# TensorE's hardware loop over the recurrence: a body of four chunks in place of two

## The edit

The loop takes 14 rounds of four chunks in place of 28 rounds of two. Chunks, their order, buffers and waits are the same. Only TensorE calls this function.

```diff
                 for c in range(4):
                     body(c, c % 2)
-                with eng.Fori(2, NC // 2 - 2) as pair:
-                    c = pair * 2
-                    body(c, 0)
-                    body(c + 1, 1)
+                with eng.Fori(1, NC // 4 - 1) as four:
+                    for k in range(4):
+                        body(four * 4 + k, k % 2)
                 for c in range(NC - 4, NC):
                     body(c, c % 2)
```

## What the kernel has to compute

```python
def step(carry, inp):
    W1c, b1c = carry
    xq, xk, xv, et = inp
    Z1 = xk @ W1c + b1c
    grad = _ln_l2_bwd(Z1, xv - xk, g, bb)
    Attn1 = jnp.tril(xq @ xk.swapaxes(-1, -2))
    b1_bar = b1c - jnp.tril(et) @ grad
    Z1_bar = xq @ W1c - et * Attn1 @ grad + b1_bar
    last_eta = et[..., -1, :, None]
    W1n = W1c - (last_eta * xk).swapaxes(-1, -2) @ grad
    b1n = b1c - (last_eta * grad).sum(-2, keepdims=True)
    return ((W1n, b1n), xq + _ln(Z1_bar, g, bb, EPS_IN))
```

## The kernel as it stood

| | |
|---|---|
| median of 3 runs | 648.5 us (646.54 to 652.31) |
| the profiled execution | 648.8 us, span 647.0 us |
| TensorE matmuls (PE) | 518.0 us busy, 80%, x12222 |
| TensorE weight loads (PEld) | 366.8 us busy, 57%, x12222 |
| DVE | 466.6 us busy, 72% |
| ACT, POOL | 368.8 us (57%), 342.6 us (53%) |
| recurrence | from about 167 us to about 491 us of the span |
| granted TensorE clock in the recurrence | 0.50 |

### One profiled run, no edit

The page is one execution under the profiler, slowest core; times in us unless marked ns, Lnnn a source line. Parts: engine busy times, 40 slices in busy tenths (PEclk is TensorE's granted clock), DMA queues, the critical chain, the costliest instruction groups (busy, mean ns, idle before and its releaser), DMA issues. The chain is left out here.

```text
span 647.0 us, 29616 instructions
## 1 busy us (share of the span) xinstructions
PE 518.0 (80%) x12222; PEld 366.8 (57%) x12222; DVE 466.6 (72%) x1436; ACT 368.8 (57%) x1173; POOL 342.6 (53%) x596
## 2 busy tenths in 40 slices
PE   0399999896458888888888888888786799769996
PEld 0144444343447787787777777777674344355552
DVE  6466888887547888888888888888884457527441
ACT  0344443322436777777777788877674386353432
POOL 1258888766325555555555555555653475402223
PEclk9999999989555555555555555555556899969998
DMA  9101111111840000000000000000005100000112
GB/s 343 70 0 42 41 37 38 41 33 34 178 102 4 1 1 1 1 1 1 1 0 1 1 1 1 0 2 1 0 4 216 65 1 2 0 1 33 67 59 105
DMA packets 9991, 24.68 MB, mean 38 GB/s; under 512 B 1973, under 2 KB 2638, under 8 KB 9678
## 3 DMA queue, kind: packets, MB, share of 16 engines
q1 hardware_dynamic: 9934, 24.01, 12.2%
HBM read 11.42 MB, written 4.19 MB: 24 GB/s over the span
## 5 line engine op out<-in xcount | busy, mean ns | idle before, releaser
L801 PE MATMUL PS<-work 32*32 32x32 f32 x4064 | 84.1, 238 | 40.1 <-DVE work L963 31.9
L801 PEld LDWEIGHTS PS<-work 32*32 32x32 f32 x4064 | 80.3, 152 | 51.5 <-issue 48.6
L1036 POOL TENSOR_TENSOR work<-work,mask 128x256 f32<-128x256 f32 x64 | 46.7, 730 | 91.1 <-DVE work L963 72.2
L790 PE MATMUL PS<-work 64*32 64x64 f32 x2048 | 69.3, 310 | 17.8 <-ACT work L1107 14.5
L790 PEld LDWEIGHTS PS<-work 64*32 64x32 f32 x2048 | 55.6, 164 | 24.7 <-issue 23.2
L813 PE MATMUL PS<-work 32*64 32x32 f32 x2016 | 68.3, 292 | 1.0 <-issue 1.0
L813 PEld LDWEIGHTS PS<-work 32*64 32x64 f32 x2016 | 59.7, 216 | 5.2 <-issue 1.1
L500 PE MATMUL PS<-X,work 128*128 128x512 f32 x128 | 59.1, 606 | 0.1
L1020 POOL TENSOR_TENSOR work<-KP,cst 128x256 f32<-128x256 f32 x64 | 39.2, 612 | 23.9 <-DVE work L925 17.7
L619 POOL TENSOR_TENSOR work<-work 128x512 f32<-128x512 f32 x32 | 43.9, 1372 | 6.7 <-DVE work L562 6.1
L1332 POOL TENSOR_TENSOR TK<-TK 128x512 f32<-128x512 f32 x15 | 18.9, 1278 | 53.2 <-ACT TK L1475 53.2
(11 more groups left out here) (151 smaller groups left out, 1271.1 us busy)
## 6 DMA issues: line engine op xcount, KB each, us to landing
X<-in_x SPq DMA_DIRECT2D x4, 1024.0 KB, 8.0
TK<-KP SPq DMA_DIRECT2D x64, 64.0 KB, 1.9
X<-QP SPq DMA_DIRECT2D x8, 512.0 KB, 9.0
TK<-in_x SPq DMA_DIRECT2D x4, 1024.0 KB, 8.1
out<-TK SPq DMA_DIRECT2D x16, 256.0 KB, 2.2
work<-in_rope SPq DMA_DIRECT2D x2, 512.0 KB, 9.3
cst<-in_consts SPq DMA_DIRECT2D x1, 289.0 KB, 4.9
work<-in_wk SPq DMA_DIRECT2D x1, 256.0 KB, 11.2
```

The lines of the kernel that those rows point to most:

```text
L790: mm = nc.tensor.matmul(PS[HD * a:HD * a + HD, ZB[p], b * ZW:b * ZW + ZW], KT2[p][r:r + 64, k * B + b, :, :].rearrange("p e t -> p (e t)") ...
L801: mm = nc.tensor.matmul(PS[HD * a:HD * a + HD, bank, b * width:b * width + HD], AM[p][HD * a:HD * a + HD, b, part, :, :].rearrange("p e t ...
L1036: nc.gpsimd.tensor_tensor(AM[p].rearrange("p b s e t -> p (b s) e t"), S1[p].unsqueeze(2).broadcast_to([P, 2 * B, E, CS]), mask2.rearrange ...
```

## Timing with the edit

Change in run time: -0.3%.

The four-chunk body takes 646.85 us (median of 20 runs, 644.76 to 649.43), the two-chunk body 648.71 us (20 runs, 646.54 to 652.31): ratio 0.997, interval 0.9956 to 0.9983. The gain of 1.9 us is clear of the noise and well under 1%. The profiled execution took 645.79 us with a span of 644.0 us.

The account below looks back on a forecast made before the run. The prediction took the recurrence, a ring of DVE and TensorE, as the bound: 14 fewer branches give -1.4 us, first loading of the larger body +1.0 us, together -0.4 us, so 648.0 us, range 644.5 to 656.0 us.

Parts of the forecast that it names:

- within 1%: Whole kernel: time within 1% of the kernel before, chance 0.76; faster by over 1% 0.03, slower by over 1% 0.21.
- The sum behind it: TensorE's loop in the recurrence: -1.4 us for branches dropped, +1.0 us for added code, together -0.4 us, giving 648 us.
- the recurrence: The chunk loop, taken as a ring: DVE's gradient, TensorE's matmuls, DVE again; two chunks with one branch take 9.74 us.
- What can move is the branch back and the loading of code.: TensorE's loop: same work in the same order, so only the branch to its head and code loading can change.
- A branch costs 0.10 us on the path, 14 give back 1.4 us.: TensorE's loop: two chunks take 9.74 us with a branch, 9.64 written out; 14 fewer branches save 1.4 us.
- The added code costs 1.0 us at first passage, by 0.37 us a packet.: TensorE's first pass through the larger body: 43 KB or 2.6 packets more to load, costing 1.0 us.
- The share: TensorE's idle on "issue" at first passages, 2.6 us over some seven packets, taken as 0.37 us a packet.
- The body of four stays loaded; one chance in five that it doesn't.: TensorE's code, about 86 KB, loads once; if not, 5.3 packets return in each of 14 rounds, say 690 us.
- The danger: TensorE's four-chunk body not staying loaded: 74 packets in all, 675 to 735 us, one chance in five.
- the ring: The recurrence: DVE's gradient, TensorE's matmuls, DVE again; a branch was said to add 0.10 us to its path.

## Afterwards

### Why the prediction was right on the time and not on its sum

The prediction was 648.0 us, 0.4 us under the kernel before; measured were 646.85 us, 1.9 us under it (ratio 0.997, 0.9956 to 0.9983), and 0.9974 in a second series. Direction, range and "within 1%" held. The sum behind it was about the recurrence alone, and there two traces of each kernel show 0.1 us less, not 0.4. That the time fell clearly is not what the sum describes; as far as the sum goes, the direction was luck.

**The main cause.** The gain lies mostly ahead of the recurrence, where both kernels run the same program. Two traces of each kernel, cut at the first and the last gradient, differ in the mean by 1.6 us ahead of the recurrence, 0.1 us in it and 0.9 us behind it. These 2.6 us are more than the 1.9 us between the medians; 0.65 us of them come from one trace, whose TensorE clock came back sooner in the convolution (8.02 us for 192 matmuls, 9.30 to 9.37 us in the other three), and without it 1.9 us are left. Of the 1.6 us, 1.1 us are one pair of DVE operations (L568) near 124 us, beside which GpSimd's L622 starts 0.03 us later: the pair took 3.5 us in all three traces with the two-chunk loop and 2.4 us in all three with the four-chunk loop. The rest is a start 0.3 us earlier and about 0.2 us less waiting for a DMA before DVE's last pair. That this pair's time counts is shown: with the two-chunk loop left alone and a wait that put GpSimd second there, the pair took 1.4 us, the first gradient came 2.2 us earlier, and the kernel took 646.76 us beside 649.19, ratio 0.9967. Saved time on the next pairs was passed on only in part: with the wait one block later DVE's pairs took 3.2 us less and the kernel 0.9 us less.

Why the four-chunk loop's pair came out quicker is not shown, and the size of the body alone does not decide it: with the body of two and two more chunks written out behind the loop the pair took 2.4 us as well (and the kernel 649.07 us, as its recurrence was 2.5 us longer), while with two more chunks ahead of the loop, and with a body of eight, it took 3.5 us.

The Trainium skill, page "SBUF — State Buffer", section "Who interferes with whom", says that DVE and GpSimd share a port pair and that the order of issue decides who blocks. The trace agrees that they disturb each other: L568 takes 0.74 us undisturbed and 1.75 to 1.85 us where L622 holds it up. Which of the two goes first it does not show, as DVE starts 0.03 us ahead in the quick and in the slow case alike.

**Step by step.**

- "What can move is the branch back and the loading of code." This step failed. A change of TensorE's code went with another outcome of a near tie between two other engines, some 70 us before the first changed instruction runs (124 against 196 us).
- "A branch costs 0.10 us on the path, 14 give back 1.4 us." Right mechanism, too large. A steady round of four takes 19.38 us where two rounds of two take 19.46, 0.08 us for a branch, and from gradient 8 to 55 the rounds took 228.1 us in place of 228.8 (means of two traces), 0.7 us for twelve branches; at that price 14 are worth 0.8 us. The price is not a constant: with the same 28 passes made into 14 outer rounds of an inner loop of two the kernel took 7.1 us more, as TensorE idles for only about 0.3 us per chunk, in which a branch can hide.
- "The added code costs 1.0 us at first passage, by 0.37 us a packet." First passage did cost 1.3 us more (49.8 against 48.4 us, gradient 0 to 8). But the same shift of the code took 0.65 us out of the last four chunks (19.41 against 20.06 us), which a price per packet cannot see. The net is 0.6 us. (The share was also counted over seven packets, where the first round's 2.6 and the last four chunks' 5.3 make 7.9; that gives 0.33 us a packet and 0.9 us.) A stop cost 0.27 us in one place and 1.19 us in another, and in one kernel's last chunks there was none. With the same amount of code, two chunks written out ahead of the loop gave 645.58 us and two behind it 649.07 us.
- "The body of four stays loaded; one chance in five that it doesn't." It stayed: 28 packets in place of 25. The danger was real one size further: a body of eight took 703.8 us with 111 packets.

The Trainium skill, page "Runtime: NRT & Kernel Launch", section "Instruction fetch mechanics", calls the cost of crossing a 16 KiB boundary mostly hidden. Here TensorE stood idle for up to 1.19 us where its code passed on to the next 16 KB, in a ring that waits for it; the measurement decides.

### What to carry to other kernels

Unroll a hardware loop only as far as its body stays in the engine's instruction buffer, and read that off the instruction queue's packets: three more for a body of four, 86 more for a body of eight and 54 us lost. A branch that falls into an engine's spare time is nearly free: price it by the period of the ring with and without it, not by its length. Dropping it also moves the places at which code packets end, and two placements of the same amount of code differed by 3.5 us here. When a gain of a few tenths of a per cent is to be explained, cut both traces at the same landmarks first, ahead of the changed code too, with a second trace of each kernel.

### What the hardware showed that was not expected

- A near tie of 0.03 us between DVE and GpSimd has two outcomes, 2.4 and 3.5 us for DVE's pair, and an explicit wait beats both (1.4 us). At 124 us GpSimd idled 1.02 us for it, and the kernel still gained 2.1 us or more.
- TensorE's first passage of code stopped it for 0.27 to 1.19 us at a time inside the recurrence, and for 3.1 to 5.0 us at two places near 180 and 188 us. From 165 to 185 us the core's DMA engines moved 202 GB/s in the mean; whether that lengthened these two stops was not tested.
- After the same idle time of 3.79 us, TensorE's granted clock stayed at half of full for another 2.7 us of matmuls in one trace and 5.3 us in another: 8.02 and 9.30 us for the same 192 matmuls.
